# Embedding lookups of a recommendation tower: four fields of the first quarter as products of whole tables in place of gathers

## The chip, the core and the metric

One core of a Trainium2 chip runs the whole program. The metric is device time in microseconds (us); lower is better. The trace is one profiled execution. The engines are TensorE (PE; its weight loads are PEld), VectorE (DVE), ScalarE (ACT), GpSimd (POOL) and SyncE (SP); SP, ACT and POOL also issue DMAs.

## What is computed

A batch of 2048 rows has 40 ids each. Every id picks a row of 64 floats out of the table of its field; the tables have 1000, 1250, 12500 or 125000 rows. For each of the 780 pairs of fields (i < j) a 64x64 matrix stands between the two rows, and the 780 scalars with 16 dense features go through three small layers:

```python
e = stack([tbl_f[ids[:, f]] for f in range(40)], axis=1)      # 2048 x 40 x 64
z = einsum('bie,fie,bif->bi', e[:, rowidx], param, e[:, colidx])   # 780 pairs
h = concatenate([z, dense_ctx], axis=1)
h = maximum(h @ W_top1 + b_top1, 0)                           # 796 -> 512
h = maximum(h @ W_top2 + b_top2, 0)                           # 512 -> 256
y = h @ W_top3                                                # 256 -> 1
```

All of it is float32.

## The kernel before

**Tiling.** The batch is cut into 4 quarters of 512 rows (`t`), the fields into 20 pairs (`p`), with two fields of 64 values on the 128 partitions. A quarter has 200 jobs (`n`); over the whole kernel a job has the number j = 200 t + n, to 799. A job multiplies the values of one pair by a 128x128 block of weights into `u` in PSUM (`contract`, L546 to L553: two halves of 64 rows side by side on TensorE), and VectorE multiplies that by the other fields' values into `prod` (L507; L512 for a "cross" job; L516 and L518 for an "inner" one). Group G (fields 4G to 4G+3, pairs 2G and 2G+1) has 4G+2 jobs and starts at job `START[G]`: 0, 2, 8, 18, 32, 50, 72, 98, 128, 162. In the first five groups of the first quarter the jobs stand pair by pair (`FIRST_LIST`), so that few of them need a late pair. `sum_batch` (L577) then adds products over partitions with matmuls by ones in column tiles of 32, four side by side; from the first quarter's later part on, most rounds of four jobs are first folded to half by an adding DMA that POOL issues (L408).

**How values come in.** POOL issues one indirect DMA per field and 128 rows: `gather` (L391), 8 for each pair, into one of `NAT_SLOTS` = 7 slots of `nat`. In the first quarter all gathers of the first 14 pairs stand at job 0, so they are issued back to back. TensorE transposes the pair into `x_ps` (`transpose_pair`, L530), ScalarE copies it into `q_sb` (`copy_pair`, L428), and for use as the other field SP spreads it into `emb_t` by 4 DMAs (`spread_pair`, L357). `x_ps` is one bank: each user waits for the one before it.

**Order.** All engines run through the same positions j; what stands at a position is issued ahead of the job of that number. `pair_position` gives the job ahead of which a pair is transposed: in the first quarter pairs 0 and 1 at 0, then 2 at 2, 3 at 4, 4 at 8, 5 at 12, 6 at 18, 7 at 24, 8 at 32, 9 at 40, 10 at 44, 11 at 47, 12 at 66. TensorE may be 3 jobs ahead of VectorE (`U_SLOTS`). Each engine works strictly in its written order, so TensorE stands still at a pair that has not been gathered, even where other jobs could run.

**Loads.** SP first loads the ids of the first quarter (L361), the constants `ident`, `two`, `four` (L362 to L364), three chunks of 5 jobs' weights (L343) and the other ids. A further chunk is issued when the third chunk before it has been used up. The weights of the layers are loaded in one go at job `START[3]` = 18 (`w1`, 1792 KB, at L372, the rest at L373 to L376). Their first use is at job 213. TensorE waits for the three constants ahead of everything else. In later quarters the gathers are laid evenly over the jobs from 84 before the quarter to 116 after its start (`gather_position`).

Of the kernel before, what the change touches and what calls it, by code (L numbers as in the profile page):

```python
# [8 lines left out]
I32 = mybir.dt.int32  # L9
# [3 lines left out]
P = 128  # L13
# [50 lines left out]
DMA = 16  # L64
Z_LAG = 13
EARLY_LAG = 6
FOLD_SEMS = 8


# [46 lines left out]
            for n in ROUND_JOBS[t, r]}  # L116


def pair_index(r, c):
    return r * (2 * FIELDS - 1 - r) // 2 + c - r - 1  # L120


def z_rows():
# [70 lines left out]
def gather_position(t, p, n):  # L194

    if t == 0:
        return 0 if p < 2 * NAT_SLOTS else START[6] - 16 + 8 * (p - 2 * NAT_SLOTS) + n
    return t * JOBS - 84 + 10 * p + 10 * n // 8 + (1 if p == NAT_SLOTS else 0)


def sum_position(t, b):
# [19 lines left out]
    return (t + 1) * JOBS + 56  # L221


def build(nc, tables, ids, w_chunks, w1, b1, w2, b2, w3, dense_t, identity, ones_two, ones_four, out):
    with ExitStack() as ctx:
        def sb(name, shape, dt=F32):
            return ctx.enter_context(nc.sbuf_tensor(name, shape, dt))
# [24 lines left out]
        ident = sb("ident", [P, P])  # L252
        two = sb("two", [P, 62])
        four = sb("four", [P, 60])

        u = ps("u", [P, U_SLOTS, 2, QB])
        z_ps = ps("z_ps", [P, QB])
# [47 lines left out]
        gathers_at = {j: [] for j in range(END)}  # L305
        for t in T:
            for p in range(PAIRS):
                for n in range(2 * BT):
                    gathers_at[gather_position(t, p, n)].append((t, p, n))
        sums_at = {j: [] for j in range(END + Z_LAG)}  # L310
        for t in T:
# [25 lines left out]
        @block.sync  # L337
        def _(sp):
            def load_w(g):
                if g >= W_SLOTS:  # L340

                    sp.wait_ge(u_ready, (g - W_SLOTS + 1) * CHUNK)
                sp.dma_start(w_sb[:, g % W_SLOTS, :, :].rearrange("p n m -> p (n m)"), w_chunks[g if g < CHUNKS else CHUNKS + g % CHUNKS]  # L343
                             ).then_inc(w_loaded[g % W_SLOTS], DMA)

            def spread_pair(t, p):
                G, h = divmod(p, 2)
                if G == QUADS - 1:
# [12 lines left out]
            sp.dma_start(ids_sb[:, 0, :], ids[:, 0, :]).then_inc(ids_loaded, DMA)  # L361
            sp.dma_start(ident[:], identity).then_inc(consts_loaded, DMA)  # L362
            sp.dma_start(two[:], ones_two).then_inc(consts_loaded, DMA)
            sp.dma_start(four[:], ones_four).then_inc(consts_loaded, DMA)  # L364
            for g in range(W_SLOTS):
                load_w(g)
            sp.dma_start(ids_sb[:, 1:, :], ids[:, 1:, :]).then_inc(ids_rest_loaded, DMA)
            for j in range(END):
                for t, p in pairs_at[j]:
                    spread_pair(t, p)  # L370
                if j == START[3]:
                    sp.dma_start(w1_sb[:], w1).then_inc(mlp_weights_loaded, DMA)  # L372
                    sp.dma_start(w2_sb[:], w2).then_inc(mlp_weights_loaded, DMA)  # L373
                    sp.dma_start(w3_sb[:], w3).then_inc(mlp_weights_loaded, DMA)
                    sp.dma_start(b1_sb[:], b1).then_inc(mlp_weights_loaded, DMA)
                    sp.dma_start(b2_sb[:], b2).then_inc(mlp_weights_loaded, DMA)  # L376
                g, at = divmod(j, CHUNK)
                if at == CHUNK - 1 and g + W_SLOTS < QUARTERS * CHUNKS:
                    load_w(g + W_SLOTS)

        @block.gpsimd
        def _(pool):
            def gather(t, p, n):
                g = t * PAIRS + p
                if n == 0 and g >= NAT_SLOTS:

                    at, before = divmod(g - NAT_SLOTS, PAIRS)
                    pool.wait_ge(x_ready, x_number["pair", at, before] + 1)
                f, b = divmod(n, BT)
                col = (2 * p + f) * BT + b  # L390
                nc.gpsimd.indirect_dma_start(  # L391
                    out=nat[:, g % NAT_SLOTS, b, f, :], out_offset=None, in_=tables[2 * p + f],
                    in_offset=bass.IndirectOffsetOnAxis(ap=ids_sb[:, t, col:col + 1], axis=0),
                ).then_inc(gathered[g % NAT_SLOTS], DMA)

            pool.wait_ge(ids_loaded, DMA)
            for j in range(END):
                for t, p, n in gathers_at[j]:
                    if t == 1 and p == 0 and n == 0:
                        pool.wait_ge(ids_rest_loaded, DMA)  # L400
                    gather(t, p, n)
                t, n = divmod(j, JOBS)
                fold = t, ROUND_END.get((t, n))
                if fold in FOLD_DMA or fold in FOLD_POOL:
                    pool.wait_ge(prod_ready, j + 1)
                    low, high = (PROD_SLOT[t * JOBS + m] for m in ROUND_JOBS[fold][:2])
                if fold in FOLD_DMA:
                    nc.gpsimd.dma_start(prod[:, low:low + 2, :, :], prod[:, high:high + 2, :, :], accum_op=ALU.add  # L408
                                        ).then_inc(folded[FOLD_DMA[fold] % FOLD_SEMS], DMA)
                elif fold in FOLD_POOL:  # L410
                    for k in range(2):
                        add = nc.gpsimd.tensor_tensor(prod[:, low + k, :, :], prod[:, low + k, :, :],  # L412
                                                      prod[:, high + k, :, :], ALU.add)
                    add.then_inc(pool_folded, 1)

        @block.scalar
        def _(act):
# [28 lines left out]
            def copy_z(t, b):  # L446
# [2 lines left out]
                rows = slice(0, DENSE_ROW if z_block == LAST else P)  # L449
                nc.scalar.activation(z_t[rows, z_block, :], z_ps[rows, :], ACT.Copy).then_inc(z_copied, 1)  # L450

            load_dense(0)
            for j in range(END):
                for t, p in pairs_at[j]:
                    copy_pair(t, p)
                for t, m in h1_rest_at[j]:
                    if t == 0 and m == 0:
                        act.wait_ge(mlp_weights_loaded, 5 * DMA)
# [30 lines left out]
        @block.vector  # L489
        def _(dve):  # L490
            sums_done = 0
            for j in range(END):
                t, n = divmod(j, JOBS)
                if PROD_BEFORE[j] is not None:
# [27 lines left out]
        def _(pe):  # L522
            def transpose_pair(t, p):
                g = t * PAIRS + p
                pe.wait_ge(gathered[g % NAT_SLOTS], (g // NAT_SLOTS + 1) * (2 * BT * DMA))
                n = x_number["pair", t, p]
                if n > 0:
                    pe.wait_ge(x_taken, n)
                for b in range(BT):
                    mm = nc.tensor.transpose(x_ps[:, b * P:b * P + P],  # L530
                                             nat[:, g % NAT_SLOTS, b, :, :].rearrange("p a e -> p (a e)"), ident[:])
                mm.then_inc(x_ready, 1)

            def contract(t, n):
# [69 lines left out]
            pe.wait_ge(consts_loaded, 3 * DMA)  # L604
            for j in range(END):
                for t, p in pairs_at[j]:
                    transpose_pair(t, p)
                for t, m in h1_at[j]:
                    if t == 0 and m == 0:
                        pe.wait_ge(mlp_weights_loaded, 5 * DMA)  # L610
# [106 lines left out]
```

## Time and profile before

| | us |
|---|---|
| median of 3 runs (1274.27 to 1275.43) | 1274.32 |
| the profiled execution, device time | 1273.62 |
| the profiled execution, span of the trace | 1271.8 |

| engine | busy us | share of the span |
|---|---|---|
| PE | 1215.7 | 96% |
| PEld (runs beside PE) | 427.9 | 34% |
| DVE | 934.5 | 73% |
| POOL | 758.4 | 60% |
| ACT | 84.6 | 7% |

The profiled execution's device time is 1.8 us more than its span, and 0.7 us less than the median. Busy time is a mean over the whole run; stages have to be looked at by themselves. A float32 matmul appears as two instructions, and ends of matmuls are modelled, so that rates are read from one start to the next.

### The profile page before, as it was taken

Reading aid. Unit: us, or ns where it says so; the run is one execution under the profiler, and the core shown is the slowest. Engines: PE = TensorE matmul, PEld = TensorE weight load, DVE = VectorE, ACT = ScalarE, POOL = GpSimd, SP = SyncE. Lnnn points to the kernel's source line nnn. Section 1 sums busy time; section 2 is a strip of 40 time slices with the busy share of each in tenths; the row PEclk is TensorE's granted clock in tenths of the full one; section 3 lists DMA queues with packets and bytes.
Section 4 is the critical chain, followed back from the end, with each engine's and each line's share of the span. In section 5 each row is a group of like instructions: output and inputs, shape, how many; then the busy total and the mean of one; then the engine's idle time right before and its main releaser. Section 6 shows DMA issues by size and latency. Waiting matters only on the chain.

```text
span 1271.8 us, 15044 instructions
## 1 busy us (share of the span) xinstructions
PE 1215.7 (96%) x6016; PEld 427.9 (34%) x6016; DVE 934.5 (73%) x840; ACT 84.6 (7%) x137; POOL 758.4 (60%) x767
## 2 busy tenths in 40 slices
PE   1579999999999999999999999999999999999999
PEld 0233333333333333333333333333333333333333
DVE  0357788888855688899874678898884568899970
ACT  0000000000110000000010000000010000000001
POOL 6777766677643567777753357777763355774420
PEclk9889999999999999999999999999999999999999
DMA  3243369998954879998975579999995477998840
GB/s 85 72 154 84 90 150 209 221 205 193 214 130 102 176 174 212 218 208 189 220 181 123 127 151 213 212 209 205 199 211 124 109 175 167 214 198 202 188 106 0
DMA packets 74684, 210.56 MB, mean 166 GB/s; under 512 B 20020, under 2 KB 20404, under 8 KB 60536
## 3 DMA queue, kind: packets, MB, share of 16 engines
q0 software_dynamic: 36176, 135.31, 54.6%
q1 hardware_dynamic: 38304, 74.15, 18.3%
q8 instruction: 48, 0.79, 0.3%
q10 hardware_dynamic: 136, 0.14, 0.0%
q14 instruction: 20, 0.16, 0.0%
HBM read 76.35 MB, written 0.01 MB: 60 GB/s over the span
## 4 chain that ended last, share of the span: by engine, by line
PE 85%; POOL 6%; DMA 4%; issue 2%; DVE 2%; SPq 0%; ACT 0%; DVEq 0%; POOLq 0%
PE u L551 49%; PE z_ps L577 19%; PE x_ps L588 6%; POOL nat L391 6%; PE x_ps L530 3%; PE u L546 3%; DMA w_sb<-in_w_chunks 2%; PE u L588 2%; DVE prod L507 2%; PE x_ps L594 2%; DMA prod<-prod 1%; PE u L553 1%; DMA nat<-in_tbl,ids_sb 1%; PE u L645 1%; PE x_ps L600 0%
## 5 line engine op out<-in xcount | busy, mean ns | idle before, releaser
L507 DVE TENSOR_TENSOR prod<-u,emb_t 128x1024 f32<-128x1024 f32 x720 | 834.6, 1217 | 223.0 <-PE u L553 216.3
L551 PE MATMUL u<-q_sb,w_sb 64*128 64x512 f32 x1520 | 736.8, 614 | 9.9 <-ACT q_sb L428 6.9
L553 PE MATMUL u<-q_sb,w_sb 64*128 64x512 f32 x1520 | 737.4, 614 | 0.0
L391 POOL DMA_INDIRECT nat<-in_tbl,ids_sb x640 | 619.7, 968 | 197.1 <-issue 193.7
L551 PEld LDWEIGHTS u<-q_sb,w_sb 64*128 64x128 f32 x1520 | 261.6, 188 | 422.8 <-issue 253.4
L577 PE MATMUL z_ps<-prod,four 128*32 128x512 f32 x1952 | 272.1, 600 | 2.6 <-DVE prod L518 1.5
L553 PEld LDWEIGHTS u<-q_sb,w_sb 64*128 64x128 f32 x1520 | 261.4, 188 | 0.0
L408 POOL DMA_DIRECT2D prod<-prod x109 | 105.9, 972 | 243.3 <-DVE prod L507 224.1
L577 PEld LDWEIGHTS z_ps<-prod,four 128*32 128x32 f32 x1952 | 52.7, 108 | 171.4 <-issue 101.6
L530 PE MATMUL x_ps<-ident,nat 128*128 128x128 f32 x320 | 54.8, 296 | 41.4 <-DMA nat<-in_tbl,ids_sb 41.4
L428 ACT ACTIVATE q_sb<-x_ps 128x512 f32<-128x512 f32 x80 | 47.9, 598 | 637.5 <-PE x_ps L530 615.2
L588 PE MATMUL x_ps<-z_t,w_sb 128*128 128x512 f32 x168 | 78.5, 607 | 0.0
L512 DVE TENSOR_TENSOR prod<-u,q_sb 128x1024 f32<-128x1024 f32 x40 | 48.6, 1216 | 37.4 <-PE u L553 37.4
L530 PEld LDWEIGHTS x_ps<-ident,nat 128*128 128x128 f32 x320 | 35.0, 145 | 103.9 <-issue 70.8
L516 DVE TENSOR_TENSOR prod<-u,q_sb 64x512 f32<-64x512 f32 x40 | 27.2, 680 | 35.5 <-PE u L548 35.5
L588 PEld LDWEIGHTS x_ps<-z_t,w_sb 128*128 128x128 f32 x168 | 29.9, 189 | 47.6 <-issue 47.6
L412 POOL TENSOR_TENSOR prod<-prod 128x1024 f32<-128x1024 f32 x14 | 32.8, 2358 | 21.3 <-DVE prod L507 21.2
L548 PE MATMUL u<-q_sb,w_sb 64*128 64x512 f32 x80 | 44.8, 640 | 0.0
L546 PE MATMUL u<-q_sb,w_sb 64*128 64x512 f32 x80 | 44.7, 640 | 0.0
L577 PE MATMUL z_ps<-prod,two 128*32 128x512 f32 x240 | 42.3, 605 | 0.0
L450 ACT ACTIVATE z_t<-z_ps 128x512 f32<-128x512 f32 (+1 forms) x28 | 16.7, 597 | 314.8 <-PE z_ps L577 270.0
L518 DVE TENSOR_TENSOR prod<-u,q_sb 64x512 f32<-64x512 f32 x40 | 27.8, 695 | 0.6
(24 smaller groups left out, 136.7 us busy)
## 6 DMA issues: line engine op xcount, KB each, us to landing
prod<-prod POOLq DMA_DIRECT2D x109, 1024.0 KB, 8.3
w_sb<-in_w_chunks SPq DMA_DIRECT2D x160, 320.0 KB
emb_t<-q_sb SPq DMA_DIRECT2D x288, 64.0 KB
nat<-in_tbl,ids_sb POOLq DMA_INDIRECT x640
w_sb<-in_w SPq DMA_DIRECT2D x1, 1792.0 KB, 7.8
w_sb<-in_w SPq DMA_DIRECT2D x1, 512.0 KB, 8.1
ids_sb<-in_ids SPq DMA_DIRECT2D x1, 240.0 KB, 4.8
z_t<-in_dense_t ACTq DMA_DIRECT2D x4, 32.0 KB, 1.9
```

Of the source, the lines that this page charges most:

```text
L391: nc.gpsimd.indirect_dma_start(out=nat[:, g % NAT_SLOTS, b, f, :], out_offset=None, in_=tables[2 * p + f], in_offset=bass.IndirectOffsetOn ...
L408: nc.gpsimd.dma_start(prod[:, low:low + 2, :, :], prod[:, high:high + 2, :, :], accum_op=ALU.add).then_inc(folded[FOLD_DMA[fold] % FOLD_SE ...
L428: nc.scalar.activation(q_sb[:, q_slot(t, p), :], x_ps[:], ACT.Copy).then_inc(x_taken, 1)
L507: nc.vector.tensor_tensor(prod[:, slot, :, :], u[:, j % U_SLOTS, :, :], emb_t[:, g, half:half + 1, :].to_broadcast([P, 2, QB]), ALU.mult). ...
L512: nc.vector.tensor_tensor(prod[:, slot, :, :], u[:, j % U_SLOTS, :, :], q_sb[:, s:s + 1, :].to_broadcast([P, 2, QB]), ALU.mult).then_inc(p ...
L530: mm = nc.tensor.transpose(x_ps[:, b * P:b * P + P], nat[:, g % NAT_SLOTS, b, :, :].rearrange("p a e -> p (a e)"), ident[:])
L546: nc.tensor.matmul(u[:, j % U_SLOTS, 1, :], w[0:E, :], q_sb[0:E, q_slot(t, p), :], start=True, stop=True)
L548: nc.tensor.matmul(u[:, j % U_SLOTS, 0, :], w[E:P, :], q_sb[E:P, q_slot(t, p - 1), :], start=True, stop=True).then_inc(u_ready, 1)
L551: nc.tensor.matmul(u[:, j % U_SLOTS, 0, :], w[0:E, :], q_sb[0:E, q_slot(t, p), :], start=True, stop=True)
L553: nc.tensor.matmul(u[:, j % U_SLOTS, 1, :], w[E:P, :], q_sb[E:P, q_slot(t, p), :], start=True, stop=True).then_inc(u_ready, 1)
L577: mm = nc.tensor.matmul(z_ps[32 * a:32 * a + 32, :], pattern, prod[:, PROD_SLOT[t * JOBS + n], a % 2, :], start=(half == 0 and opens(r, a) ...
L588: mm = nc.tensor.matmul(to, w1_sb[:, k, m * P:m * P + P], z_t[:, k, :], start=(k == 0), stop=(k == LAST))
```

## The change

The fields are put in another order on the host, so that four fields with tables of 1000 rows (1, 6, 7 and 16) come first, as pairs 0 and 1; parameters, ids and tables are permuted to match. For the first quarter these two pairs are not gathered. ACT loads the four tables whole, as 125 partitions of 8 rows (2 KB each), into space that `h1` uses later. SP spreads each field's 512 ids over 125 partitions, into space that `w1` uses later. VectorE compares the ids with the row numbers of a partition, 8 times for each field, and writes ones and zeros (125x512) into `prod`. TensorE multiplies the tables by these in 8 steps for each field, with the field's 64 values as rows 0 to 63 or 64 to 127 of `x_ps`; copying and spreading follow as before. POOL begins with the gathers of pair 2.

`w1` is loaded in 7 blocks of 256 KB at jobs 110, 114, ... 134, and the other layers' weights at job 138. The gathers of later quarters are laid out anew: 8 per 11.5 jobs from 95 jobs ahead of the quarter, 8 per 8 jobs from 13 ahead, and 8 per 11.5 jobs again from 60 after its start.

```diff
+FIRST_FIELDS = (1, 6, 7, 16)
+PICKED = len(FIRST_FIELDS) // 2
+FIELD_ORDER = list(FIRST_FIELDS) + [c for c in range(FIELDS) if c not in FIRST_FIELDS]
+SMALL = 1000
+PICK_ROWS = 125
+PICKS = SMALL // PICK_ROWS
...
+W1_POSITION = 110
...
-    return t * JOBS - 84 + 10 * p + 10 * n // 8 + (1 if p == NAT_SLOTS else 0)
+    if p < NAT_SLOTS:
+        return t * JOBS - 95 + (23 * p + 23 * n // 8) // 2
+    if p < 16:
+        return t * JOBS - 13 + 8 * (p - NAT_SLOTS) + n
...
+        small = h1[0:PICK_ROWS, :, :].rearrange("p f (k e) -> p f k e", e=E)
+        ids_spread = w1_sb[0:PICK_ROWS, 0:2 * PICKED, :].bitcast(I32)
+        picks = prod[0:PICK_ROWS, PROD_SLOTS - PICKED * PICKS:, :, :]
...
-                for n in range(2 * BT):
+                for n in range(2 * BT if (t, p) >= (0, PICKED) else 0):
...
+            sp.dma_start(pick_rows_sb[:], pick_rows).then_inc(pick_rows_loaded, DMA)
+            for i in range(2 * PICKED):
+                sp.dma_start(ids_spread[:, i, :], ids_first[i:i + 1, :].to_broadcast([PICK_ROWS, QB])
+                             ).then_inc(ids_spread_loaded[i], DMA)
             sp.dma_start(ident[:], identity).then_inc(consts_loaded, DMA)
...
-                if j == START[3]:
-                    sp.dma_start(w1_sb[:], w1).then_inc(mlp_weights_loaded, DMA)
+                if W1_POSITION <= j < W1_POSITION + 4 * KT and (j - W1_POSITION) % 4 == 0:
+                    k = (j - W1_POSITION) // 4
+                    if k == 0:
+                        sp.wait_ge(picked, 2 * PICKED * PICKS)
+                    sp.dma_start(w1_sb[:, k, :], w1[:, k, :]).then_inc(mlp_weights_loaded, DMA)
+                if j == W1_POSITION + 4 * KT:
                     sp.dma_start(w2_sb[:], w2).then_inc(mlp_weights_loaded, DMA)
...
-                if n == 0 and g >= NAT_SLOTS:
+                if n == 0 and g >= NAT_SLOTS + PICKED:
...
+                act.dma_start(small[:, i, :, :].rearrange("p k e -> p (k e)"),
+                              tables[i].rearrange("(p k) e -> p (k e)", k=PICKS)).then_inc(small_loaded[i], DMA)
...
+            dve.wait_ge(pick_rows_loaded, DMA)
+            for p in range(PICKED):
+                for k in range(PICKS):
+                    for f in range(2):
+                        if k == 0:
+                            dve.wait_ge(ids_spread_loaded[2 * p + f], DMA)
+                        nc.vector.tensor_scalar(picks[:, p * PICKS + k, f, :], ids_spread[:, 2 * p + f, :],
+                                                pick_rows_sb[:, k:k + 1], None, ALU.is_equal).then_inc(picked, 1)
...
-                pe.wait_ge(gathered[g % NAT_SLOTS], (g // NAT_SLOTS + 1) * (2 * BT * DMA))
+                times = g // NAT_SLOTS + (0 if g % NAT_SLOTS < PICKED else 1)
+                pe.wait_ge(gathered[g % NAT_SLOTS], times * (2 * BT * DMA))
...
+            def pick_pair(p):
+                n = x_number["pair", 0, p]
+                if n > 0:
+                    pe.wait_ge(x_taken, n)
+                for f in range(2):
+                    pe.wait_ge(small_loaded[2 * p + f], DMA)
+                for k in range(PICKS):
+                    for f in range(2):
+                        pe.wait_ge(picked, (p * PICKS + k) * 2 + f + 1)
+                        mm = nc.tensor.matmul(x_ps[E * f:E * f + E, :], small[:, 2 * p + f, k, :],
+                                              picks[:, p * PICKS + k, f, :], start=(k == 0), stop=(k == PICKS - 1))
                 mm.then_inc(x_ready, 1)
...
-                    transpose_pair(t, p)
+                    if t == 0 and p < PICKED:
+                        pick_pair(p)
+                    else:
+                        transpose_pair(t, p)
...
```

## Rows read from the trace of the kernel before

**Rows 1.** Windows: busy us (instructions) by stretch, then granted clock, DMA share, GB/s.

```profile
64.00:96.00 32.00, 25.21 (x116) 10.63 (x118) 16.76 (x16) 1.79 (x3) 24.16 (x26) 0.85 0.51 156
...
160.00:1272.00 1112.00, 1104.11 (x5458) 386.01 (x5454) 854.71 (x768) 74.96 (x122) 639.62 (x638) 1.00 0.79 175
```

**Rows 2.** Waits of PE: who for whom, us in total, times, longest us.

```profile
PE x_ps L530 <- DMA nat<-in_tbl,ids_sb: 41.4, 7, 14.8
...
PE u L551 <- DMA w_sb<-in_w_chunks: 2.7, 3, 1.3
...
PE z_ps L577 <- DMA prod<-prod: 1.1, 1, 1.1
```

**Rows 3.** Timeline of POOL: start us, us, what, idle before it and releaser.

```profile
3.33 1.18 POOL L391 DMA_INDIRECT nat<-in_tbl,ids_sb  x1 [2.88 <-DMA ids_sb<-in_ids]
...
12.35 0.95 POOL L391 DMA_INDIRECT nat<-in_tbl,ids_sb  x1 [0.30 <-issue]
...
82.33 0.95 POOL L391 DMA_INDIRECT nat<-in_tbl,ids_sb  x1 [0.30 <-issue]
...
122.36 0.94 POOL L391 DMA_INDIRECT nat<-in_tbl,ids_sb  x1 [0.30 <-issue]
```

**Rows 4.** Timeline of PE: transposes of pairs 0, 6, 7, 8 and 11.

```profile
14.84 1.09 PE L530 MATMUL x_ps<-ident,nat 128*128 128x128 f32 x4 [14.84 <-DMA nat<-in_tbl,ids_sb]
...
78.37 0.66 PE L530 MATMUL x_ps<-ident,nat 128*128 128x128 f32 x4
...
89.31 0.66 PE L530 MATMUL x_ps<-ident,nat 128*128 128x128 f32 x4 [3.67 <-DMA nat<-in_tbl,ids_sb]
...
102.90 0.66 PE L530 MATMUL x_ps<-ident,nat 128*128 128x128 f32 x4
...
125.13 0.65 PE L530 MATMUL x_ps<-ident,nat 128*128 128x128 f32 x4
```

**Rows 5.** Timeline of PE: job matmuls, slow and fast, and a sum.

```profile
47.57 1.06 PE L551 MATMUL u<-q_sb,w_sb 64*128 64x512 f32 x1
...
48.43 1.06 PE L551 MATMUL u<-q_sb,w_sb 64*128 64x512 f32 x1
...
104.33 0.66 PE L551 MATMUL u<-q_sb,w_sb 64*128 64x512 f32 x1 [0.78 <-ACT q_sb L428]
...
104.84 0.59 PE L551 MATMUL u<-q_sb,w_sb 64*128 64x512 f32 x1
...
105.27 0.59 PE L551 MATMUL u<-q_sb,w_sb 64*128 64x512 f32 x1
...
106.25 1.93 PE L577 MATMUL z_ps<-prod,four 128*32 128x512 f32 x16
```

**Rows 6.** Timeline of DVE: products of jobs 18 to 23, and of 30 and 31.

```profile
80.97 6.88 DVE L507 TENSOR_TENSOR prod<-u,emb_t 128x1024 f32<-128x1024 f32 x6 [4.58 <-PE u L553]
...
100.13 1.21 DVE L512 TENSOR_TENSOR prod<-u,q_sb 128x1024 f32<-128x1024 f32 x1
...
101.95 0.69 DVE L518 TENSOR_TENSOR prod<-u,q_sb 64x512 f32<-64x512 f32 x1
```

**Rows 7.** Timeline of SP: the spreads of a pair and the first layer's load.

```profile
66.55 2.41 SPq L357 DMA_DIRECT2D emb_t<-q_sb  x4
...
82.14 0.58 SPq L372 DMA_DIRECT2D w_sb<-in_w  x1
```

**Rows 8.** DMA queues (packets, MB, share of 16 engines) and issues (KB each, us to landing).

```profile
q1 hardware_dynamic: 38304, 74.15, 18.3%
...
q10 hardware_dynamic: 136, 0.14, 0.0%
...
z_t<-in_dense_t ACTq DMA_DIRECT2D x4, 32.0 KB, 1.9
...
y<-y_row ACTq DMA_DIRECT2D x4, 2.0 KB
```

**Rows 9.** Window of jobs 110 to 139, columns as above.

```profile
215.00:255.00 40.00, 40.00 (x214) 13.85 (x212) 35.76 (x32) 1.79 (x3) 22.82 (x24) 1.00 0.98 218
```

More of the change, by code:

```diff
@@ L116, with pair_index, pair_param @@
             for n in ROUND_JOBS[t, r]}
-def pair_index(r, c):
+def pair_index(i, j):
+    r, c = sorted((FIELD_ORDER[i], FIELD_ORDER[j]))
     return r * (2 * FIELDS - 1 - r) // 2 + c - r - 1
+def pair_param(param, i, j):
+    w = param[:, pair_index(i, j), :]
+    return w if FIELD_ORDER[i] < FIELD_ORDER[j] else w.T
 def z_rows():
@@ L197, in gather_position @@
         return 0 if p < 2 * NAT_SLOTS else START[6] - 16 + 8 * (p - 2 * NAT_SLOTS) + n
-    return t * JOBS - 84 + 10 * p + 10 * n // 8 + (1 if p == NAT_SLOTS else 0)
+    if p < NAT_SLOTS:
+        return t * JOBS - 95 + (23 * p + 23 * n // 8) // 2
+    if p < 16:
+        return t * JOBS - 13 + 8 * (p - NAT_SLOTS) + n
+    return t * JOBS + 60 + (23 * (p - 16) + 23 * n // 8) // 2
 def sum_position(t, b):
@@ L221, in y_position, with build @@
     return (t + 1) * JOBS + 56
-def build(nc, tables, ids, w_chunks, w1, b1, w2, b2, w3, dense_t, identity, ones_two, ones_four, out):
+def build(nc, tables, ids, ids_first, pick_rows, w_chunks, w1, b1, w2, b2, w3, dense_t, identity, ones_two, ones_four, out):
     with ExitStack() as ctx:
@@ L254, in build @@
         four = sb("four", [P, 60])
+        pick_rows_sb = sb("pick_rows_sb", [PICK_ROWS, PICKS])
+        small = h1[0:PICK_ROWS, :, :].rearrange("p f (k e) -> p f k e", e=E)
+        ids_spread = w1_sb[0:PICK_ROWS, 0:2 * PICKED, :].bitcast(I32)
+        picks = prod[0:PICK_ROWS, PROD_SLOTS - PICKED * PICKS:, :, :]
         u = ps("u", [P, U_SLOTS, 2, QB])
@@ L265, in build @@
         dense_loaded = sem("dense_loaded")
+        pick_rows_loaded = sem("pick_rows_loaded")
+        ids_spread_loaded = [sem(f"ids_spread_loaded_{i}") for i in range(2 * PICKED)]
+        small_loaded = [sem(f"small_loaded_{i}") for i in range(2 * PICKED)]
+        picked = sem("picked")
         gathered = [sem(f"gathered_{s}") for s in range(NAT_SLOTS)]
@@ L450, in copy_z @@
                 nc.scalar.activation(z_t[rows, z_block, :], z_ps[rows, :], ACT.Copy).then_inc(z_copied, 1)
+            for i in range(2 * PICKED):
+                act.dma_start(small[:, i, :, :].rearrange("p k e -> p (k e)"),
+                              tables[i].rearrange("(p k) e -> p (k e)", k=PICKS)).then_inc(small_loaded[i], DMA)
             load_dense(0)
@@ L457, in _ @@
                     if t == 0 and m == 0:
-                        act.wait_ge(mlp_weights_loaded, 5 * DMA)
+                        act.wait_ge(mlp_weights_loaded, (KT + 4) * DMA)
                     relu_h1(t, m)
@@ L531, in transpose_pair @@
                                              nat[:, g % NAT_SLOTS, b, :, :].rearrange("p a e -> p (a e)"), ident[:])
+                mm.then_inc(x_ready, 1)
+            def pick_pair(p):
[9 more added lines that the diff above has]
+                                              picks[:, p * PICKS + k, f, :], start=(k == 0), stop=(k == PICKS - 1))
                 mm.then_inc(x_ready, 1)
@@ L606, in _ @@
                 for t, p in pairs_at[j]:
-                    transpose_pair(t, p)
+                    if t == 0 and p < PICKED:
+                        pick_pair(p)
+                    else:
+                        transpose_pair(t, p)
                 for t, m in h1_at[j]:
                     if t == 0 and m == 0:
-                        pe.wait_ge(mlp_weights_loaded, 5 * DMA)
+                        pe.wait_ge(mlp_weights_loaded, (KT + 4) * DMA)
                     if m == 0:
@@ L666 @@
                 for i in range(4):
-                    w_jobs[n, h * E:h * E + E, i * Q:i * Q + Q] = param[
-                        :, pair_index(4 * g + i, 2 * p + h), half * Q:half * Q + Q]
+                    w_jobs[n, h * E:h * E + E, i * Q:i * Q + Q] = pair_param(
+                        param, 4 * g + i, 2 * p + h)[:, half * Q:half * Q + Q]
         elif kind == "cross":
@@ L671 @@
                 for i in range(2):
-                    w_jobs[n, h * E:h * E + E, i * E:i * E + E] = param[:, pair_index(4 * g + i, 2 * p + h), :]
+                    w_jobs[n, h * E:h * E + E, i * E:i * E + E] = pair_param(param, 4 * g + i, 2 * p + h)
         else:
-            w_jobs[n, E:P, 0:E] = param[:, pair_index(4 * g, 4 * g + 1), :]
-            w_jobs[n, 0:E, E:P] = param[:, pair_index(4 * g + 2, 4 * g + 3), :].T
+            w_jobs[n, E:P, 0:E] = pair_param(param, 4 * g, 4 * g + 1)
+            w_jobs[n, 0:E, E:P] = pair_param(param, 4 * g + 2, 4 * g + 3).T
     w_chunks = w_jobs.reshape(2 * CHUNKS, CHUNK, P, P).transpose(0, 2, 1, 3).reshape(2 * CHUNKS, P, CHUNK * P)
@@ L687 @@
         ones_four[i * Q:i * Q + Q, 28 + i] = 1.0
-    ids = a["ids"].reshape(QUARTERS, BT, P, FIELDS).transpose(2, 0, 3, 1).reshape(P, QUARTERS, FIELDS * BT)
-    arrays = {f"tbl_{c}": a[f"tbl_{c}"] for c in range(FIELDS)}
+    ids_first = a["ids"][:QB, list(FIRST_FIELDS)].T
+    pick_rows = np.arange(SMALL, dtype=np.float32).reshape(PICK_ROWS, PICKS)
+    ids = a["ids"][:, FIELD_ORDER].reshape(QUARTERS, BT, P, FIELDS).transpose(2, 0, 3, 1).reshape(P, QUARTERS, FIELDS * BT)
+    arrays = {f"tbl_{i}": a[f"tbl_{c}"] for i, c in enumerate(FIELD_ORDER)}
     arrays |= {
         "ids": ids,
+        "ids_first": ids_first,
+        "pick_rows": pick_rows,
         "w_chunks": w_chunks,
```

## The prediction, made before the change was run

> **What bounds the kernel now.** I read the windows by stretch first, then TensorE's waits, then the timelines of the first 130 us. From 160 us on TensorE is busy for 1104 of 1112 us at a granted clock of 1.00 [rows 1]: there only less work on TensorE, or a wait removed, is worth anything, and its waits for weights and folded products come to 2.7 and 1.1 us [rows 2]. The start is another matter. TensorE waits 41.4 us for gathers in 7 waits [rows 2], and from 64 to 96 us it is busy for 25 of 32 us at a clock of 0.85 [rows 1]. POOL's rows say why: a gather takes 0.95 us and 0.30 us pass before the next, so 8 of them, one pair, take 10 us, without a pause from 3.33 us to the last gather of pair 11 at 122.36 [rows 3]. Pair 0's last gather is issued at 12.35 and its transposes start at 14.84, 2.5 us later [rows 3, 4]. Pair 7's is issued at 82.33, but its transposes start only at 89.31, 7 us later: the first layer's load, issued at 82.14, lies in between [rows 3, 4, 7]. From pair 8 at 102.90 to pair 11 at 125.13 TensorE has no wait; these 22.2 us are its own work [rows 4]. Pair 11 was gathered at about 122.36 + 2.4 = 124.8, hardly earlier. So the start is paced by gathers up to pair 8, and nearly again at pair 11. What counts is by how much pairs 8 and 11 come sooner; all behind them is full and moves along.
>
> **The gathers that fall away.** 16 gathers less on POOL are 16 x 1.25 = 20 us. Pair p is ready 20 us earlier: pair 2 at 14.8, pair 4 at 34.8, pair 8 at 74.8, pair 11 at 104.8. The gain has that ceiling: 125.1 - 104.8 = 20.3 us. It is reached if TensorE has come so far by then. That is the rest of the sum.
>
> **When TensorE can begin.** It waits for the constants, which SP now issues behind the four spreads of ids; ACT loads four tables beside them. Together these are 8 DMAs of 125 rows of 2 KB, 2.05 MB. The queue q1 moved 74.15 MB in 18.3% of 16 x 1271.8 us, so 50 engine-us per MB [rows 8]: 103 engine-us. No row shows a DMA of 125 rows. ACT's queue shows that the shape sets the engines: 136 packets are 4 x (16 + 16) for the dense loads of 16 rows and 4 x (1 + 1) for the stores of one row [rows 8], if each engine that takes part adds one packet for its completion. Equal shares of 125 rows over at most 16 engines are 5 engines with 25 rows each. The bounds are 16 engines (103/16 = 6.4 us) and one (103 us). I take 5: 103/5 = 21 us. Counted from 2.4 us, and with 0.6 us for the constants, TensorE begins at 24.0; with 16 engines at 9. The ids of the gathers are ahead in SP's queue, so POOL still begins at about 3.3 [rows 3].
>
> The Trainium skill (DMA: Bandwidth & Descriptors, section on why a DMA increments its semaphore by 16) has the rule that a DMA takes the largest number of engines up to 16 that divides the slowest dimensions of both sides, which gives 5 here. By it, also, gathers keep all engines.
>
> **The products.** One step is one field pair's two matmuls of 125x64 by 512 columns, each two instructions. Matmuls start 0.43 us apart at the fast clock and 0.86 at the slow one [rows 5]. The two halves go to different columns; tiles of 32 columns run four abreast (16 instructions from 106.25 in 1.9 us, 0.12 each) and halves of the rows run two abreast [rows 5], so I take two abreast: 0.86 us a step, 1.7 slow. Eight steps cost between 6.9 and 13.7 us. Behind a standstill the first matmuls are slow; I take 5 us slow (2.9 steps) and the rest fast (5.1 x 0.86): 9.4 us for pair 0. With the copy's 0.8 us [rows 5], pair 1 takes 6.9 us from 34.2, again 0.8, and job 0 starts at 41.9 (before, at 26.6). VectorE's 32 comparisons are hidden: 512 values cost at most the 0.69 us of the 64x512 product [rows 6], at least perhaps half, so 5.5 to 11 us a pair. Pair 0's are made while TensorE waits for the constants, pair 1's from about 24 to 30 or 35, and TensorE ends pair 1 at 41.1. Uncovered they would cost up to 11 us.
>
> **Catching up.** Now pairs 2 to 11 are ready before they are wanted, and VectorE and the sums set the pace. Pair 1's copy ends at 41.8; its spread takes 2.4 us of issue [rows 7] and 1.9 to land as the dense load does [rows 8]. Unit products cost 6.88/6 = 1.15 us each, a cross and an inner one 2.5 together [rows 6]. Jobs 2 to 7: 4 x 1.15 + 2.5 = 7.1. Then 4.6 us pass over the sums, transposes and copy of the next pair, as before job 18 [rows 6]: 2.0 to the transposes, 2.6 from them. Pair 4 is transposed at 41.8 + 4.3 + 7.1 + 2.0 = 55.2, as late as before. Jobs 8 to 31 need 2.6 + 20 x 1.15 + 2 x 2.5 + 4.6 + 0.3 at the end, and 0.5 for small gaps at pairs 5 and 7: 36.0. Pair 8 comes at 91.2, before at 102.90: **11.7 us gained**. Pair 11 is wanted 22.2 us later, at 113.4, and has been ready since 104.8.
>
> **The rest.** The load of the first layer leaves the start, where it cost pair 7 about 4.5 us (in the sum already), for jobs 110 to 134. There the DMA share is 0.98 [rows 9], and 7 blocks, 1.8 MB, want 92 engine-us, 5.7 us of all 16. SP issues them ahead of the chunks of weights. TensorE waits for neither weights nor folds there, so chunk loads and folds have slack: cost 0 to 5.7, I take 1. The moved gathers put more of them where the layers' matmuls make jobs long, and fewer later; they can remove TensorE's three waits for weights and the one for a fold, 3.8 us [rows 2], or add as much: I take a gain of 2. POOL's wait for pair p - 7 keeps its order. Row 160 to 1272 bears a gain of 1 net. The longer counting on `gathered` costs nothing.
>
> Sum: 11.7 + 1 = 12.7 us. The profiled execution took 1273.6, which gives 1260.9 (a span of 1259.1); against the median of 1274.3 it is 1261.6, and I say **1262**.
>
> **Rivals.** *All 16 engines* share the loads. TensorE begins at 9, job 0 is at 27, pair 11 would be wanted at 98.5 and is ready at 104.8: the gathers set the pace again. The gain is 20.3, less about 1.7 for slow matmuls behind that wait (four steps at 0.86 in place of 0.43), plus 1: 1255. Against it: ACT's queue, where the number of engines follows the rows.
>
> *VectorE holds up POOL.* If the comparisons block gathers, POOL loses up to their 11 to 22 us; pair 11 is then ready at 116 to 127 in place of 104.8, against 113.4 wanted: 1264 to 1275, and with 16 engines 1264 and up. No row shows it: gathers keep their 1.25 us beside VectorE's products [rows 3], but these read PSUM. The Trainium skill (SBUF — State Buffer, sections on the two sides and on who interferes with whom) says that a `tensor_scalar` in a two-port mode locks GpSimd out while DMA descriptors are to be written. By it a comparison would take about half the longer time, and POOL lose at most 11 us: an estimate of 1264.
>
> *The halves of a product run one after the other.* Pair 0 takes 16.3 us, pair 1 13.8, and job 0 starts at 55.7, 13.8 later than forecast: the gain is gone, 1275. For it: no row shows tiles of 64 columns.
>
> *One engine carries each load of 125 rows.* This is the case on the slow side. TensorE begins at 106, 82 us after the forecast, and as everything else is long ready, that is lost in full: 12.7 - 82 = 69 us slower, 1344. It decides as soon as job 0 starts behind 54.6. For it: the stores of one row use one engine [rows 8]. Against: 125 rows divide evenly.
>
> **Chances.** Forecast 0.53 (its own range 1257 to 1267: packets 20% slower or faster are 4 us, the rest 0 to 5.7); all engines 0.24; VectorE holds POOL up so that it counts 0.09, nine tenths of it still faster; halves in turn 0.06, mostly within 0.2%; one engine 0.04; slower for other reasons, such as late folds, 0.04. What a measurement can tell from no change is about 0.2%, 2.5 us: faster means below 1271.8. That gives faster 0.86, same 0.06, slower 0.08. The range of 1254 to 1270 takes in the first two cases and most of the third.
>
> **What would show it.** POOL's first gather is still at 3.3 and pair 11's last at 102; later would mean that ids or comparisons hold it up. TensorE's first matmul is at about 24 (9: all engines; 106: one). The start-to-start distance of two matmuls of one field is 0.86 us or more in `pick_pair`. Job 0 is near 42, pair 4 near 55, pair 8 near 91 and pair 11 near 113, with no wait for a gather. No wait of TensorE for weights or folds appears at jobs 110 to 140. I would be wrong above all if the loads use other engines than I take.

## The result, and the profile after

The changed kernel's median is 1266.2 us (6 runs, 1260.9 to 1268.5) against 1274.4 before. The ratio is 0.9921, with an interval of 0.9909 to 0.9932: 10 us less, by it, and 8.2 by the medians. The forecast was 1262. The profiled execution took 1262.7 us with a span of 1260.9, so it is a good one among its runs, and it is 10.9 us shorter than the one before. Two facts need a cause: the gain is by the medians some 4 us smaller than the forecast, and the runs lie 7.6 us apart, where those of the kernel before, timed beside them, lie 1.2 apart (3.4 to 5.7 in the groups of runs below).

The windows of the changed kernel answer to [rows 1] and, the last three, to [rows 9]:

```profile
64.00:96.00 32.00, 29.56 (x166) 10.47 (x166) 23.36 (x23) 1.79 (x3) 24.23 (x26) 1.00 0.36 93
160.00:1261.00 1101.00, 1091.39 (x5386) 381.36 (x5382) 845.13 (x758) 73.78 (x120) 632.57 (x631) 1.00 0.80 178
200.00:220.00 20.00, 20.00 (x114) 6.58 (x106) 17.97 (x16) 0.60 (x1) 16.06 (x17) 1.00 1.01 236
220.00:240.00 20.00, 20.00 (x112) 6.95 (x108) 17.28 (x16) 1.20 (x2) 12.73 (x14) 1.00 1.04 247
240.00:260.00 20.00, 17.13 (x94) 5.83 (x93) 15.52 (x15) 0.00 (x0) 11.05 (x12) 1.00 1.01 265
```

From 64 to 96 us TensorE is now busy for 29.6 of 32 us at full clock (25.2 at 0.85 before). But from 240 to 260 it is busy for only 17.1 of 20 us. Its waits, against [rows 2]:

```profile
PE x_ps L600 <- DMA four<-in_ones_four: 23.3, 1, 23.3
...
PE u L621 <- DMA w_sb<-in_w_chunks: 5.7, 4, 2.9
```

No wait for a gather is left. One wait of 23.3 us for the constants has come, and the waits for weights have grown from 2.7 to 5.7 us. TensorE's timeline, with the two products (`pick_pair`), the first job, and the transposes of pairs 4, 8 and 11, answers to [rows 4]; the last row is job 140:

```profile
23.28 9.32 PE L600 MATMUL x_ps<-prod,h 125*64 125x512 f32 x32 [23.28 <-DMA four<-in_ones_four]
33.30 7.09 PE L600 MATMUL x_ps<-prod,h 125*64 125x512 f32 x32 [0.70 <-ACT q_sb L471]
41.18 0.66 PE L621 MATMUL u<-q_sb,w_sb 64*128 64x512 f32 x1 [0.79 <-ACT q_sb L471]
...
54.13 0.66 PE L587 MATMUL x_ps<-ident,nat 128*128 128x128 f32 x4
...
90.20 0.66 PE L587 MATMUL x_ps<-ident,nat 128*128 128x128 f32 x4
...
112.43 0.66 PE L587 MATMUL x_ps<-ident,nat 128*128 128x128 f32 x4
...
244.27 0.69 PE L621 MATMUL u<-q_sb,w_sb 64*128 64x512 f32 x1 [2.87 <-DMA w_sb<-in_w_chunks]
```

Pair 8 comes at 90.2 (before 102.9) and pair 11 at 112.4 (125.1): 12.7 us are gained at the start. Then 2.9 us are lost at job 140, in a wait for weights. Further on about 1 us is gained. That makes 10.9.

POOL, against [rows 3], and VectorE's comparisons:

```profile
4.49 1.20 POOL L434 DMA_INDIRECT nat<-in_tbl,ids_sb  x1 [4.04 <-DMA ids_sb<-in_ids]
...
16.03 1.03 POOL L434 DMA_INDIRECT nat<-in_tbl,ids_sb  x1 [0.30 <-issue]
17.36 4.84 POOL L434 DMA_INDIRECT nat<-in_tbl,ids_sb  x1 [0.30 <-issue]
22.51 0.94 POOL L434 DMA_INDIRECT nat<-in_tbl,ids_sb  x1 [0.30 <-issue]
23.76 1.25 POOL L434 DMA_INDIRECT nat<-in_tbl,ids_sb  x1 [0.30 <-issue]
25.31 1.28 POOL L434 DMA_INDIRECT nat<-in_tbl,ids_sb  x1 [0.30 <-issue]
```

```profile
11.52 0.71 DVE L545 TENSOR_SCALAR prod<-w_sb,pick_rows_sb 125x512 f32<-125x512 int32 x1 [11.52 <-DMA w_sb<-in_ids_first]
15.66 6.42 DVE L545 TENSOR_SCALAR prod<-w_sb,pick_rows_sb 125x512 f32<-125x512 int32 x16 [3.43 <-DMA w_sb<-in_ids_first]
22.61 6.24 DVE L545 TENSOR_SCALAR prod<-w_sb,pick_rows_sb 125x512 f32<-125x512 int32 x15 [0.52 <-DMA w_sb<-in_ids_first]
```

While VectorE compares, most gathers take 1.2 to 1.3 us, and one took 4.84; between and after the comparisons it is 0.94 again. POOL also begins 1.2 us later, as its ids land later beside the loads. Pair 11's last gather is issued at 108.6. Pure removal of 16 gathers would give 102.4. By the 2.4 us that the forecast allows for landing it was ready at about 111, and it was wanted at 112.4: about 1 us to spare. (Where TensorE did wait for this pair, in runs below, its transposes began 2.5 to 3.4 us behind the last gather.)

How many engines the loads used can be counted on ACT's queue, against [rows 8]:

```profile
q10 hardware_dynamic: 656, 1.16, 0.3%
```

It had 136 packets before. The 520 more are 4 x (125 + 5): read so, each load of 125 rows brings 125 data packets and 5 for completion, and ran on 5 engines. By the Trainium skill's rule (DMA: Bandwidth & Descriptors, why a DMA increments its semaphore by 16) it had to be 5, and the trace agrees.

### The profile page after: what moved, and what is told of

Its sections match the earlier page's. It is cut to its first block, busy times and chain, and to the rows that moved or that the text cites. A ratio compares the mean times of both kernels' runs of the same rounds, so it can differ in the third digit from the quotient of the medians.

```text
span 1260.9 us, 15190 instructions
## 1 busy us (share of the span) xinstructions
PE 1220.4 (97%) x6072; PEld 427.1 (34%) x6072; DVE 947.4 (75%) x872; ACT 84.6 (7%) x137; POOL 747.9 (59%) x751
## 4 chain that ended last, share of the span: by engine, by line
PE 92%; DMA 4%; DVE 2%; SPq 1%; issue 1%; ACT 1%; DVEq 0%
PE u L621 52%; PE z_ps L647 20%; PE x_ps L658 6%; PE x_ps L587 4%; DMA w_sb<-in_w_chunks 3%; PE u L616 3%; PE u L658 2%; PE x_ps L664 2%; DVE prod L562 1%; PE x_ps L600 1%; PE u L623 1%; DMA four<-in_ones_four 1%; PE u L718 1%; ACT q_sb L471 0%; PE x_ps L670 0%
## 5 line engine op out<-in xcount | busy, mean ns | idle before, releaser
L621 PE MATMUL u<-q_sb,w_sb 64*128 64x512 f32 x1520 | 729.8, 609 | 12.9 <-ACT q_sb L471 6.9
L623 PE MATMUL u<-q_sb,w_sb 64*128 64x512 f32 x1520 | 730.4, 609 | 0.0
L434 POOL DMA_INDIRECT nat<-in_tbl,ids_sb x624 | 609.0, 976 | 193.4 <-issue 188.8
L621 PEld LDWEIGHTS u<-q_sb,w_sb 64*128 64x128 f32 x1520 | 258.6, 186 | 423.1 <-issue 246.0
L623 PEld LDWEIGHTS u<-q_sb,w_sb 64*128 64x128 f32 x1520 | 258.5, 186 | 0.0
L451 POOL DMA_DIRECT2D prod<-prod x109 | 106.0, 973 | 240.6 <-DVE prod L562 231.4
L571 DVE TENSOR_TENSOR prod<-u,q_sb 64x512 f32<-64x512 f32 x40 | 27.2, 679 | 35.0 <-PE u L618 35.0
L587 PE MATMUL x_ps<-ident,nat 128*128 128x128 f32 x312 | 51.2, 287 | 0.0
L616 PE MATMUL u<-q_sb,w_sb 64*128 64x512 f32 x80 | 43.9, 628 | 0.0
L618 PE MATMUL u<-q_sb,w_sb 64*128 64x512 f32 x80 | 43.8, 628 | 0.0
L600 PE MATMUL x_ps<-prod,h 125*64 125x512 f32 x64 | 16.4, 672 | 24.0 <-DMA four<-in_ones_four 23.3
```

Source lines behind the costliest of these rows:

```text
L434: nc.gpsimd.indirect_dma_start(out=nat[:, g % NAT_SLOTS, b, f, :], out_offset=None, in_=tables[2 * p + f], in_offset=bass.IndirectOffsetOn ...
L587: mm = nc.tensor.transpose(x_ps[:, b * P:b * P + P], nat[:, g % NAT_SLOTS, b, :, :].rearrange("p a e -> p (a e)"), ident[:])
L616: nc.tensor.matmul(u[:, j % U_SLOTS, 1, :], w[0:E, :], q_sb[0:E, q_slot(t, p), :], start=True, stop=True)
L618: nc.tensor.matmul(u[:, j % U_SLOTS, 0, :], w[E:P, :], q_sb[E:P, q_slot(t, p - 1), :], start=True, stop=True).then_inc(u_ready, 1)
L621: nc.tensor.matmul(u[:, j % U_SLOTS, 0, :], w[0:E, :], q_sb[0:E, q_slot(t, p), :], start=True, stop=True)
L623: nc.tensor.matmul(u[:, j % U_SLOTS, 1, :], w[E:P, :], q_sb[E:P, q_slot(t, p), :], start=True, stop=True).then_inc(u_ready, 1)
```

## The experiments

Three theories stand against each other for the spread and for what is missing: POOL is held up by the comparisons (A); the loads and constants at the start land at varying times (B); the first layer's blocks stand in a stretch where the DMA engines are full (C). The first four runs were made for A and B; C came out of their profiles.

**The same kernel again.** No edit.

> The changed kernel once more, for the spread of its runs (1260.9 to 1268.5, where the kernel before keeps within 1.2 us). Theory A, POOL held up by the comparisons: pair 11's last gather, at 108.7 in the first profile where its transposes were wanted at 112.4, comes later in some runs, and TensorE then waits for a gather at pair 11; slow runs are so. Theory B, the load and the constants land at varying times: the first matmul (23.3) and job 0 (41.2) move by as much as the run. Both expect a median near 1266 and a spread of 5 us or more.

Median 1266.2 (1259.3 to 1268.0), ratio 0.9924 [0.9904, 0.9944]. The profile is of a longer run (1265.7), 3.0 us longer in span than the first. First matmul at 23.6, job 0 at 42.1, pair 11 at 113.3 without a wait: B explains 0.9 us, A nothing. From job 128 to job 162 it took 49.1 us, against 47.2 in the first profile and 44.3 before the change. Here TensorE's wait is at job 150, and behind it the matmuls run slow:

```profile
258.52 1.22 PE L621 MATMUL u<-q_sb,w_sb 64*128 64x512 f32 x1 [3.14 <-DMA w_sb<-in_w_chunks]
```

The granted clock was 1.00 from 220 to 240 us and 0.95 from 240 to 260.

**Comparisons of two tensors.**

```diff
...
-nc.vector.tensor_scalar(picks[...], ids_spread[...], pick_rows_sb[:, k:k + 1], None, ALU.is_equal)
+nc.vector.tensor_tensor(picks[...], ids_spread[...], pick_rows_sb[:, k:k + 1].to_broadcast([PICK_ROWS, QB]), ALU.is_equal)
...
```

> The 32 comparisons are made as a product-like operation of two tensors (the row number repeated along the free dimension) in place of one tensor and a scalar. Theory A (the comparisons lock POOL out): every gather keeps 1.25 us to the next, none of 4.8 us; pair 11's last gather comes near 103.5 in place of 108.7; a comparison takes about 0.6 us in place of 0.40 from start to start and stays hidden; runs within 2 us and a median near 1262. Theory B (landing of the loads): gathers may change, but the runs still spread by 5 us or more, median near 1266. Rival to A: gathers are late because their descriptors or packets wait behind the loads on the busy DMA engines, and the long gather of 4.8 us stays.

POOL's gathers beside the comparisons:

```profile
16.53 0.94 POOL L434 DMA_INDIRECT nat<-in_tbl,ids_sb  x1 [0.30 <-issue]
17.78 0.94 POOL L434 DMA_INDIRECT nat<-in_tbl,ids_sb  x1 [0.30 <-issue]
19.03 0.94 POOL L434 DMA_INDIRECT nat<-in_tbl,ids_sb  x1 [0.30 <-issue]
```

A comparison now starts every 0.62 us in place of 0.40, and no gather beside the comparisons is longer than 0.94: pair 11's last gather is at 103.9, 4.7 us sooner than in the first profile of the changed kernel and 2.3 sooner than in the second (106.3). Over all profiles it is at 105.6 to 108.7 with comparisons of one tensor and at 103.2 to 104.2 with those of two. So the hold-up was the comparisons' doing, and not that of full DMA engines. This is the effect that the Trainium skill (SBUF — State Buffer, on who interferes with whom) describes for an operation of one tensor in a two-port mode. But the median is 1267.1 (1259.5 to 1268.2), ratio 0.9919 [0.9896, 0.9942], where 1262 and a spread of 2 us were expected: nothing gained, and the spread is the same. The hold-up of A is true and has no price here, as pair 11 was not yet late. This profile is of a run of 1267.9, and has the largest wait for weights, 4.9 us at job 150, again with slow matmuls:

```profile
242.39 0.69 PE L622 MATMUL u<-q_sb,w_sb 64*128 64x512 f32 x1 [0.76 <-DMA w_sb<-in_w_chunks]
...
260.50 1.22 PE L622 MATMUL u<-q_sb,w_sb 64*128 64x512 f32 x1 [4.93 <-DMA w_sb<-in_w_chunks]
```

**128 rows.** The four tables get 24 rows of zeros.

```diff
-SMALL = 1000
+SMALL = 1024
...
-PICK_ROWS = 125
+PICK_ROWS = 128
...
```

> The four tables are padded with zero rows to 1024 rows, so that tables and ids lie on 128 partitions and not on 125. If the number of engines follows the number of rows (5 for 125, 16 for 128): the loads land by about 10, first matmul at 9 to 12, job 0 near 28 in place of 41. TensorE would want pair 11 near 99, but POOL, still held up by comparisons, has its last gather near 108: it waits there, and the time is 1258 to 1262. If 125 rows use all engines already and something else is late, first matmul stays near 23 and the time near 1266.

```profile
q10 hardware_dynamic: 712, 1.19, 0.3%
```

ACT's queue has 712 packets: 136 + 4 x (128 + 16), so 16 engines. TensorE begins 10 us sooner, and job 0 comes at 30.6 (28 expected):

```profile
13.11 8.87 PE L600 MATMUL x_ps<-prod,h 128*64 128x512 f32 x32 [13.11 <-DMA four<-in_ones_four]
22.69 7.09 PE L600 MATMUL x_ps<-prod,h 128*64 128x512 f32 x32 [0.70 <-ACT q_sb L471]
30.56 0.66 PE L621 MATMUL u<-q_sb,w_sb 64*128 64x512 f32 x1 [0.79 <-ACT q_sb L471]
```

Most of the gain is not kept: TensorE waits 1.5 us for pair 7's gather and 4.0 for pair 11's (last one issued at 105.6), and slow matmuls follow. Span 1255.6 in the profile; median 1262.9 (1257.4 to 1268.2; 1258 to 1262 expected), ratio 0.9913 [0.9891, 0.9934], an interval that overlaps that of the changed kernel.

**Both.** 

> Both edits: 128 rows and comparisons of two tensors. Theory A: POOL is not held up, pair 11's last gather near 103.5, its transposes near 106 in place of 112.4, so about 6 us less than the changed kernel's first profile: 1255 to 1258. If the comparisons' form does not matter to POOL: the same time as with 128 rows alone. If the loads of 125 rows were not the hindrance: the same as with the comparisons alone.

Median 1260.5 (1255.5 to 1265.2), ratio 0.9895 [0.9872, 0.9917]. Pair 11 comes at 106.0 in the profile (108.6 with 128 rows alone, 112.4 in the changed kernel). 1255 to 1258 was expected. The spread of 10 us covers up what it is worth.

**The blocks at job 44.**

```diff
...
-W1_POSITION = 110
+W1_POSITION = 44
...
```

> The changed kernel with W1_POSITION at 44 in place of 110: the same 7 blocks at jobs 44 to 68, where the DMA share is about 0.33 and not 1.04. Theory C: the blocks load the queues so far that weights for jobs 140 or 150 come 3 to 5 us late, by an amount that differs from run to run, and this is both the missing time and the spread. Then jobs 128 to 162 take 44.3 us as before the change (47.2, 49.1 and 52.0 in three profiles of the late blocks), TensorE's waits for weights fall to about 3 us, the median is 1258 to 1260 and the runs lie within 2 us. Rival: the spread comes from the start; then the median is below 1266 by the 3 us of the first profile only, and the runs still spread by 5 us or more.

```profile
PE u L621 <- DMA w_sb<-in_w_chunks: 2.9, 3, 1.4
```

```profile
220.00:240.00 20.00, 20.00 (x108) 6.72 (x106) 17.53 (x17) 1.20 (x2) 12.82 (x14) 1.00 1.03 227
240.00:260.00 20.00, 20.00 (x108) 7.05 (x106) 18.36 (x17) 0.00 (x0) 12.46 (x14) 1.00 0.86 195
```

Median 1259.7, and the runs lie within 1.0 us (1259.6 to 1260.5), ratio 0.9878 [0.9859, 0.9896]. Jobs 128 to 162 take 44.3 us. C holds: the layers' weights where the change has them (the blocks, and the rest at job 138) cost 6.5 us by the medians (5.5 by the ratios), 2.9 in the first profile, and they make the spread.

How a chunk of weights comes late is seen on SP. For the chunk of job 140 in the changed kernel, and then in this run:

```profile
225.33 6.48 SPq L390 DMA_DIRECT2D emb_t<-q_sb  x4
231.85 1.70 SPq L414 DMA_DIRECT2D w_sb<-in_w  x1
233.59 1.09 SPq L376 DMA_DIRECT2D w_sb<-in_w_chunks  x1
```

```profile
228.07 13.46 SPq L376 DMA_DIRECT2D w_sb<-in_w_chunks  x3
```

Behind four slow spreads and a block, SP issues the chunk at 233.6, 5.5 us later than here, and TensorE gets it at 244.3. In the two longer profiles the late chunk is that of job 150. It was issued at 242.3 and 242.9, all but as soon as its place was free, yet right behind the last block and the second layer's 512 KB, and TensorE had it only 16.2 and 17.6 us later; in the kernel before and with the blocks at 44 job 150 follows some 13 us behind the issue of its chunk, without a wait.

The DMA share does not show this. Between 220 and 240 it is full with the blocks at 44 too (1.03), but at 227 GB/s in place of 247, and it falls to 0.86 behind 240, where it stayed at 1.01. Yet the profiled run with 128 rows had 1.04 at 254 GB/s and 1.01 at 258 GB/s in these two windows, and no wait there.

The change also moved gathers into this stretch: they begin at job 105 in place of 116, and from 200 to 220 us POOL has 17 instructions where it had 12. No run has the late blocks with the old gathers, so how much of the 6.5 us the blocks would cost without them is not shown.

**Blocks at 110, one per 10 jobs.**

```diff
...
-if W1_POSITION <= j < W1_POSITION + 4 * KT and (j - W1_POSITION) % 4 == 0:
+if W1_POSITION <= j < W1_POSITION + 10 * KT and (j - W1_POSITION) % 10 == 0:
...
```

The other layers' weights move from job 138 to job 180 with them.

> Blocks from job 110 again, but one per 10 jobs (110 to 170, the other layers' weights at 180) in place of one per 4. If the rate is what overloads the queues: the waits for weights near jobs 140 and 150 go from 3 to 8 us to 0 or 1, and the time is 1259 to 1262 with runs within 3 us. If any added load in this stretch is too much: waits stay, and the runs are 1262 to 1268.

```profile
220.00:240.00 20.00, 20.00 (x110) 6.92 (x108) 18.29 (x17) 1.20 (x2) 12.73 (x14) 1.00 1.03 249
240.00:260.00 20.00, 20.00 (x106) 6.78 (x103) 18.35 (x17) 0.00 (x0) 12.45 (x14) 1.00 0.94 221
```

Median 1259.9 (1259.4 to 1260.9), ratio 0.9880 [0.9863, 0.9896]: as good as the early place, with no wait at jobs 140 or 150 (one of 1.2 us stands at job 205). So it is how fast the added loads come in this stretch. The other layers' weights moved as well, here and in the run before, so their part is not told from that of the blocks.

**One load at job 18.**

```diff
...
+                if j == START[3]:
+                    sp.wait_ge(picked, 2 * PICKED * PICKS)
+                    sp.dma_start(w1_sb[:], w1).then_inc(mlp_weights_loaded, KT * DMA)
...
```

The blocks fall away, and the other layers' weights follow at the same job.

> The changed kernel with the first layer's load in one piece at job 18, where the kernel before had it, still behind the comparisons. It is issued near 73 us, when the pairs gathered next (8 and 9) are wanted 15 us later. If what counts is only that it leaves jobs 110 to 134: no wait of TensorE on it, the same as the blocks at job 44, 1259 to 1261, runs within 2 us. If the blocks themselves matter: pair 7 or 8, or a chunk of weights, comes late by up to 5 us as pair 7 did before the change: 1262 to 1265.

Median 1262.3 (1261.9 to 1263.1), ratio 0.9899 [0.9883, 0.9916]. TensorE waits 2.0 us for weights at job 30. One load in the old place costs 2.6 us more than blocks at 44, of which 1.2 in the profiles lie ahead of job 0, where the load has no part. By the medians it is 3.9 less than the change's own blocks, so the change seems to have made this part worse; but the intervals of these two ratios overlap, and the shortest runs of the changed kernel are shorter than any here.

**The old places of the gathers**, with the blocks at 44 (`gather_position` as before).

> As the one with the blocks at job 44, and with the gathers of later quarters where the kernel before had them. If moving them is worth 1 to 2 us: that much slower than with the blocks at 44 alone, with the wait of 1.3 us for a folded product near job 731 back. If it is worth nothing: the same within 0.5 us. It tells the third part of the change apart from the other two.

Median 1261.4 (1260.5 to 1263.4), ratio 0.9894 [0.9877, 0.9911]. The wait for a fold is back (0.9 us), and those for weights are 3.9 us in place of 2.9. Moving the gathers is worth 1.7 us by the medians; the intervals of the two ratios overlap, but the shortest run here is as long as the longest with the moved gathers.

**The constants first**, with the blocks at 44: SP issues them ahead of the four spreads of ids. Once with the comparisons as they are, once with those of two tensors.

> 125 rows, blocks at job 44, and the three constants ahead of the spreads of ids in SP's queue, comparisons as in the changed kernel. TensorE follows the comparisons from about 12 on; these end near 28, so job 0 comes near 31 in place of 41, pair 8 near 80. Pair 11 would be wanted at 102.5, but its last gather is issued at 106 to 109, because comparisons hold POOL up: it waits 6 to 8 us, with slow matmuls behind that. 1257 to 1260, hardly less than without the edit (1259.7). If gathers did not matter it would be 1250.

> As the one before, with comparisons of two tensors. They last until 33, job 0 comes near 35, pair 8 near 85, pair 11 is wanted near 107 and its last gather is issued at 103.5 to 104, ready at 106.4: no wait to speak of. 1253 to 1255, 4 to 5 us less than the one before although job 0 is 4 us later.

TensorE now waits for VectorE, whose ids are issued 1.7 us later and land 2.8 later (second comparison at 18.5, in the changed kernel 15.7); I had left that out. Job 0 comes at 37.1 and 39.4, not at 31 and 35. Pair 11 comes at 109.0 and 110.7. With comparisons of one tensor its last gather is at 106.5, so it is ready just when it is wanted (a wait of 0.6 us in the profile):

```profile
PE x_ps L600 <- DVE prod L545: 17.1, 2, 14.1
...
PE x_ps L587 <- DMA nat<-in_tbl,ids_sb: 0.6, 1, 0.6
```

Its runs spread from 1256.0 to 1264.9 (median 1258.0, ratio 0.9882 [0.9857, 0.9906]). That is inside the 1257 to 1260 expected, but job 0 was 6 us later than expected and the wait 0.6 us and not 6 to 8. With two tensors, last gather at 104.2, the runs keep to 1257.5 to 1259.1 (1258.5, 0.9868 [0.9852, 0.9884]), where 1253 to 1255 was expected. It fits that POOL's hold-up decides from run to run in the first of the two, and the granted clock of its two longest runs is 0.997, that of the short ones 1.000. No profile shows these long runs, so it is not shown.

**The parts together.** 128 rows, two tensors and the blocks at 44:

> 128 rows, comparisons of two tensors, and the blocks at job 44. Theory C and the gathers' pace at pair 11: 1254 to 1256 with runs within 2 us; against the blocks at 44 alone about 4 to 6 us less (pair 11 at 106 in place of 112.5, and about 2 us back for slow matmuls behind the wait at pair 11). If the blocks are not the source of the spread, the runs lie between 1251 and 1262.

Median 1256.5 (1256.1 to 1258.1), ratio 0.9852 [0.9836, 0.9868]. The gathers are the bound once more, and the slow matmuls behind that wait cost as well:

```profile
106.73 1.11 PE L588 MATMUL x_ps<-ident,nat 128*128 128x128 f32 x4 [4.36 <-DMA nat<-in_tbl,ids_sb]
107.78 1.22 PE L622 MATMUL u<-q_sb,w_sb 64*128 64x512 f32 x1
...
108.79 1.06 PE L622 MATMUL u<-q_sb,w_sb 64*128 64x512 f32 x1
```

**Pair 11 later.** In addition:

```diff
...
-        return first_of_pair(t, p) if G < BY_PAIR else START[G] - 6 + 3 * h
+        return first_of_pair(t, p) if G < BY_PAIR else START[G] - 4 + 5 * h if G == BY_PAIR else START[G] - 6 + 3 * h
...
```

> As the one before, and pair 10 is transposed at job 46 and pair 11 at job 51 in place of 44 and 47, its first use being at 52. TensorE then reaches pair 11 some 5 us later than it does now (98.3 + 5.4 = 103.7, gathered at about 106), so the wait of 4.2 us for its gather shrinks to 2 or less and the slow stretch behind it goes: 1250 to 1252. If something else holds the later jobs, no change against the one before.

```profile
101.53 0.66 PE L588 MATMUL x_ps<-ident,nat 128*128 128x128 f32 x4
...
110.72 0.66 PE L588 MATMUL x_ps<-ident,nat 128*128 128x128 f32 x4
```

No wait stands before either. Median 1250.2, all runs within 0.5 us, ratio 0.9802 [0.9787, 0.9817]. The 4 jobs that stood behind pair 11 without need of it now fill the wait, for 6.3 us, and this is the shortest of all the kernels here.

## Why the prediction was right or wrong

The time was inside the range and the sign was right, but of the sum's terms one failed. The gain was 8.2 us in place of 12.7 by the medians. That the profiled execution came within 2 us of the forecast was luck: it lost 2.9 us to the blocks, where two others lost 4.8 and 7.7.

- **Loads on 5 engines, TensorE from 24.0.** Right: 656 packets, first matmul at 23.3. The same reckoning gives 9 for 16 engines, where the runs with 128 rows began at 12.4 to 13.1, so it is not as exact as this one agreement makes it look. It left out that SP takes long to issue there: `four` was issued at 11.4 only.
- **The products.** Right: pair 0's rows span 9.3 us (9.4 forecast), pair 1's 7.1 (6.9), job 0 at 41.2 (41.9). Two halves do run side by side in tiles of 64 columns: pair 1's 32 instructions start within 7.1 us, at the fast clock. The comparisons, 0.40 us apart, were hidden.
- **Catching up.** Right in mechanism: pair 4 at 54.1 (55.2), pair 8 at 90.2 (91.2), pair 11 at 112.4 (113.4). The gain at pair 8 is 12.7, not 11.7; job 0 was 0.7 sooner.
- **The blocks, "cost 0 to 5.7, I take 1".** This is the term that failed. From TensorE's having no wait at jobs 110 to 140 I took slack for granted. The first profile lost 2.9, two others 4.8 and 7.7 from job 128 to 162, and the medians say 6.5, which is more than the 5.7 that I had as the most. That bound counted only the bytes of the blocks; it had no term for chunks of weights that are issued late or land late behind them. In two of these three the matmuls behind the wait also ran slow, which I had priced in a rival but not here.
- **The moved gathers, "a gain of 2".** 1.7 by the medians, but not all by the way that I gave. They did not remove the three waits for weights at jobs 275, 475 and 675: these were 2.7 us before the change, and are 2.9 with the blocks at 44 and 3.9 there with the old places. They removed the one for the fold (0.9).
- **VectorE holds up POOL.** The rival's mechanism is there, and the forecast's pair 11, ready since 104.8, was wrong: of the 6.3 us by which its last gather is behind a mere removal, some 5 are the comparisons', and 1.2 come from POOL's later start, which I had put at nothing. It cost nothing because TensorE came to pair 11 only at 112.4; about 1 us of the 8.6 that the forecast had to spare was left.
- **The rivals** of all engines, of halves in turn and of one engine did not come.

12.7 - 6.5 + 1.7 = 7.9 us is close to the 8.2 us of the medians. Without a cost for the blocks it would be 14.4, and with the blocks at job 44 it is 1274.4 - 1259.7 = 14.7 (15.7 against the kernel before as timed beside them).

## What to carry to other kernels

When a start that was paced by one queue is freed, note at each later point how much each of the other feeds has to spare. Where one has nothing to spare, put work that does not need it ahead of the wait: here 4 jobs were worth 6.3 us. A load moved off the start must go where the DMA engines have room; that an engine does not wait there now says nothing on how little is spare, so compare each load's landing with its first use. Mind the number of partitions of a load: 125 ran on 5 engines here and 128 on 16, and TensorE began 10 us sooner. Look at the spread of the runs, not only at the profile: one good execution hid more than half of what the blocks cost.

## What was not expected of the hardware

- Where the DMA engines are full, the issue itself takes long: between 220 and 240 us (share 1.04) each of SP's DMAs in the changed kernel took 1.1 to 1.9 us to issue, where a chunk of weights at 202.65 took 0.33, so that the ones behind them start late too (the rows stand under "The blocks at job 44"). It is so at the start as well: `ident`, behind the tables and the spreads of ids, took 4.2 us to issue at 5.4, and 0.42 in the kernel before.
- A comparison of one tensor with a value for each partition (125x512, int32 in, float32 out) starts every 0.40 us and mostly holds a gather back by 0.3 us, in the first profile once by 3.9 and in two others once by 1.5. The form with two tensors starts every 0.62 us and held none back in its first run; in the four others with it one or two gathers took 1.2 to 1.5 us at the start, for a cause that stays open.
